# A new order of the instructions of the layer phase on every engine, and the normalised rows of the feed forward made by ScalarE

### Which function is being tuned?

```python
def attn_layer(x, Wqkv, qs, ksc, Wo):            # x: (1, 2048, 128), 16 heads of 64
    q, k, v = split(x @ Wqkv)
    q, k = l2norm(q) * qs, l2norm(k) * ksc
    q = q * cos * scale + rotate_half(q) * sin * scale
    k = k * cos / scale + rotate_half(k) * sin / scale
    out = local_attention(q, k, v)               # windows of 32, softmax over 64 keys
    return out.reshape(b, n, 1024) @ Wo

def ffn_layer(x, g, bln, W1, b1, W2, b2):        # 341 hidden columns
    mu, var = x.mean(-1), x.var(-1)
    xn = (x - mu) / sqrt(var + 1e-05) * g + bln
    a, gate = split(xn @ W1 + b1)
    return a * gelu(gate) @ W2 + b2

x = x + layernorm(causal_attention(layernorm(x)))
y = layernorm(x)
for i in range(6):
    y = attn_layer(shift_tokens(y), ...) + y
    y = ffn_layer(shift_tokens(y), ...) + y
out = x + layernorm(y)
```

### What was edited?

The normalised rows of the feed forward, `(x - mu) * rstd`, were made by four VectorE instructions. Now VectorE makes one small tile, `fbias = -mu * rstd`, and ScalarE makes the rows as `scale * x + bias`. The order of the work changes on every engine. TensorE has `values` at the head of the next slot, `turn_qk(., 0)` behind `project(n, 0)`, and the feed forward's steps one slot later or elsewhere in the slot. VectorE has the division by the denominators (`soft_out`) at the end of the slot of the sums and not at the head of the next, and `normalise(., 0)` at the head of the next slot. GpSimd has the power ahead of the table, and the sine product of k ahead of that of q. ScalarE has the halo a slot earlier in its own count, behind the probabilities, and the shift for the feed forward in slot 3.

The diff, without the declarations of the new semaphore `f_bias`; 8 columns of indentation are taken off:

```diff
@@ -845,6 +845,7 @@
     stats = sb("stats", [P, 4, 6])
     mv = sb("mv", [P, 4, 2])
     frstd = sb("frstd", [P, 4])
+    fbias = sb("fbias", [P, 4])
     xr = sb("xr", [P, 4, P])
     xn = sb("xn", [P, BANK])
     gate = [sb(f"gate{j}", [FW[0], BANK]) for j in range(NF)]
...
@@ -1066,13 +1067,13 @@
                 for k, on in enumerate(live):
                     n = count_of(l, c, k)
                     if 0 in on:
-                        make_table(n, l, tile_at(c, k, 0), parity(k, 0))
                         power(n)
                     if k == 3 and 1 in fed:
                         ffn_power(ffn_count(l, c, 1))
                     if 0 in on:
+                        make_table(n, l, tile_at(c, k, 0), parity(k, 0))
+                        sines(n, 1, parity(k, 0))
                         sines(n, 0, parity(k, 0))
-                        sines(n, 1, parity(k, 0))
 
             g.wait_ge(consts_loaded, 16 * CONSTS)
             run_slots(g, chunk)
@@ -1128,10 +1129,10 @@
             def denominators(n):
                 v.wait_ge(exped, done(n))
                 v.tensor_reduce(den[:], ssx[:], AX.X, ALU.add).then_inc(den_made, 1)
-
-            def soft_out(n):
                 v.wait_ge(den_made, done(n))
                 v.reciprocal(rden[:], den[:]).then_inc(rden_made, 1)
+
+            def soft_out(n):
                 v.wait_ge(rden_made, done(n))
                 v.wait_ge(pt_full, done(n - 1))
                 v.tensor_tensor(probs[:], ssx[:], rden[:].unsqueeze(2).broadcast_to([P, G, 2 * WINDOW]),
@@ -1155,12 +1156,11 @@
                 v.wait_ge(f_mv, done(f))
                 v.tensor_scalar(frstd[:], mv[:, :, 1], LN_EPS, None, ALU.add).then_inc(f_eps, 1)
 
-            def ffn_rows(f):
+            def ffn_bias(f):
                 v.wait_ge(f_rstd, done(f))
-                for k in range(4):
-                    last = v.tensor_scalar(xr[:, k, :], f_bank[0][:, k * P:(k + 1) * P], mv[:, k, 0:1],
-                                           frstd[:, k:k + 1], ALU.subtract, ALU.mult)
-                last.then_inc(f_rows, 1)
+                v.wait_ge(f_rows, done(f - 1))
+                v.scalar_tensor_tensor(out=fbias[:], in0=mv[:, :, 0], scalar=-1.0, in1=frstd[:],
+                                       op0=ALU.mult, op1=ALU.mult).then_inc(f_bias, 1)
 
             def hidden(f, j):
                 v.wait_ge(val_full[j], done(f))
@@ -1180,18 +1180,15 @@
                 f, mlp = ffn_count(l, c, 2), 2 in fed
                 for k, on in enumerate(live):
                     n = count_of(l, c, k)
-                    if 3 in on:
-                        soft_out(n - 3)
+                    if mlp and k == 3:
+                        add_ffn(f, place_of(c, 2))
                     if 4 in on:
                         add_stream(n - 4, tile_at(c, k, 4))
                     if 1 in on:
+                        normalise(n - 1, 0, parity(k, 1))
                         cosines(n - 1, 0, parity(k, 1))
-                    if mlp and k == 1:
-                        hidden(f, 1)
-                    if mlp and k == 2:
-                        hidden(f, 2)
-                    if mlp and k == 3:
-                        add_ffn(f, place_of(c, 2))
+                    if mlp and k in (1, 2):
+                        hidden(f, k)
                     if 1 in on:
                         normalise(n - 1, 1, parity(k, 1))
                     if 0 in on:
@@ -1206,15 +1203,15 @@
                         add_products(n - 1, 1)
                     if k == 3 and 1 in fed:
                         ffn_stats(f + 1)
-                    if 0 in on:
-                        normalise(n, 0, parity(k, 0))
-                    if k == 3 and 1 in fed:
-                        ffn_rows(f + 1)
+                    if 2 in on:
+                        denominators(n - 2)
                     if mlp and k == 0:
                         v.wait_ge(ffn_loaded, 16 * FFN_LOADS * ffn_layers(l, c))
                         hidden(f, 0)
+                    if k == 3 and 1 in fed:
+                        ffn_bias(f + 1)
                     if 2 in on:
-                        denominators(n - 2)
+                        soft_out(n - 2)
 
             run_slots(v, chunk)
 
@@ -1295,6 +1292,14 @@
                 a.activation(sx[half:P, :], Z[half:P, bass.ds(place * BANK, BANK)],
                              ACT.Copy).then_inc(f_shifted, 1)
 
+            def ffn_rows(f):
+                a.wait_ge(f_bias, done(f))
+                a.wait_ge(f_back, done(f - 1))
+                for k in range(4):
+                    last = a.activation(xr[:, k, :], f_bank[0][:, k * P:(k + 1) * P], ACT.Identity,
+                                        bias=fbias[:, k:k + 1], scale=frstd[:, k:k + 1])
+                last.then_inc(f_rows, 1)
+
             def ffn_scale(f):
                 a.wait_ge(f_back, done(f))
                 a.wait_ge(val_full[NF - 1], done(f - 1))
@@ -1313,36 +1318,39 @@
                     n = count_of(l, c, k)
                     if 0 in on:
                         shift_tile(n, l, c, tile_at(c, k, 0), k)
-                    if mlp and k == 0:
-                        ffn_shift(n - 5, f, place_of(c, 2))
                     if 3 in on:
                         take_v(n - 3, parity(k, 3))
                         exps(n - 3)
                     if 4 in on:
                         take_o(n - 4)
+                    if 0 in on:
+                        copy_qk(n, 0, parity(k, 0))
                     if mlp and k == 1:
                         gelu(f, 0)
                     if 2 in on:
                         take_q(n - 2)
                     if 0 in on:
-                        copy_qk(n, 0, parity(k, 0))
                         square_qk(n, 0)
+                    if mlp and k == 1:
+                        gelu(f, 1)
+                    if k == 3 and 1 in fed:
+                        ffn_shift(n - 4, f + 1, place_of(c, 1))
                     if mlp and k == 2:
                         gelu(f, 2)
-                    if 2 in on:
-                        halo(n - 2, parity(k, 2))
-                    if mlp and k == 1:
-                        gelu(f, 1)
+                    if mlp and k == 0:
+                        ffn_rows(f)
                     if 2 in on:
                         take_k(n - 2, parity(k, 2))
                     if mlp and k == 0:
                         a.wait_ge(ffn_loaded, 16 * FFN_LOADS * ffn_layers(l, c))
                         ffn_scale(f)
                     if 0 in on:
+                        square_qk(n, 1)
                         copy_qk(n, 1, parity(k, 0))
-                        square_qk(n, 1)
                     if 3 in on:
                         take_pt(n - 3)
+                    if 1 in on:
+                        halo(n - 1, parity(k, 1))
 
             start_ahead(a, "scalar")
             a.wait_ge(inits, 4)
@@ -1463,16 +1471,33 @@
                 f, mlp = ffn_count(l, c, 2), 2 in fed
                 for k, on in enumerate(live):
                     n = count_of(l, c, k)
+                    if 4 in on:
+                        values(n - 4, parity(k, 4))
                     if 0 in on:
                         if first_of_layer(c, k, 0):
                             pe.wait_ge(w_loaded[0], (l + 1) * 16)
                         project(n, 0, k)
+                    if mlp and k < 3 and 3 in on:
+                        pe.wait_ge(sc_taken, done(n - 3))
+                    if mlp and k == 0:
+                        ffn_turn(f)
+                    if mlp and k == 1:
+                        pe.wait_ge(ffn_loaded, 16 * FFN_LOADS * ffn_layers(l, c))
+                        feature(f, 0)
+                    if 2 in on:
+                        turn_qk(n - 2, 0)
+                    if mlp and k == 3:
+                        if 3 in on:
+                            pe.wait_ge(sc_taken, done(n - 3))
+                        ffn_out(f)
                     if 4 in on:
                         if first_of_layer(c, k, 4):
                             pe.wait_ge(wo_loaded, (l + 1) * 16)
                         project_out(n - 4)
                     if mlp and k == 1:
                         feature(f, 1)
+                    if mlp and k == 2:
+                        feature(f, 2)
                     if 2 in on:
                         turn_qk(n - 2, 1)
                     if 0 in on:
@@ -1498,21 +1523,6 @@
                         if first_of_layer(c, k, 2):
                             pe.wait_ge(w_loaded[2], (l + 1) * 16)
                         project(n - 2, 2, (k - 2) % XS)
-                    if 3 in on:
-                        values(n - 3, parity(k, 3))
-                    if 2 in on and (mlp and k < 3 or k == 3 and 1 in fed):
-                        pe.wait_ge(sc_taken, done(n - 2))
-                    if mlp and k == 2:
-                        ffn_out(f)
-                    if k == 3 and 1 in fed:
```

(16 more changed lines are left out.)

### What did one profiled run look like?

One profiled execution on the slowest core, in us unless ns is written; L12 is line 12 of the kernel. 1 busy time (PEld: TensorE's weight loads), 2 busy tenths in 40 slices (PEclk: granted clock), 3 DMA queues, 4 the chain that ended last, 5 costly groups with the idle time before them and its releaser, 6 DMA issues. The chain is left out here.

```text
span 2350.0 us, 54287 instructions
## 1 busy us (share of the span) xinstructions
PE 2163.6 (92%) x21396; PEld 1330.1 (57%) x21396; DVE 2005.9 (85%) x2768; ACT 1742.3 (74%) x2070; POOL 1135.5 (48%) x507
## 2 busy tenths in 40 slices
PE   5899999995699999999999999999999999999994
PEld 2333332323366666666666666666666666666662
DVE  6579899704799999999999999999999999999984
ACT  2345565693588888888888888888888888888872
POOL 1000000002666666666666666666656666666640
PEclk7789999997899999999999999999999999999998
DMA  5200000002011111101111111111111101111000
GB/s 140 57 12 13 11 12 6 1 1 88 19 38 37 28 46 54 39 28 36 57 37 41 34 46 46 37 38 33 51 46 37 38 28 54 48 35 41 28 29 27
DMA packets 54852, 87.97 MB, mean 37 GB/s; under 512 B 16265, under 2 KB 37575, under 8 KB 54599
## 3 DMA queue, kind: packets, MB, share of 16 engines
q1 hardware_dynamic: 54599, 84.46, 12.9%
HBM read 29.51 MB, written 4.19 MB: 14 GB/s over the span
## 5 line engine op out<-in xcount | busy, mean ns | idle before, releaser
L968 POOL TENSOR_TENSOR prod_s<-qk_n,tab 128x1024 f32<-128x1024 f32 x192 | 456.1, 2376 | 538.8 <-DVE qk_n L1103 538.8
L1363 PE MATMUL pj<-wqkv_sb,xs 128*128 128x512 f32 x1152 | 562.3, 611 | 14.0 <-ACT xs L1230 7.2
L1052 POOL TENSOR_TENSOR rnorm<-ssum,minus_half 128x32 f32<-128x32 f32 x96 | 521.9, 5436 | 32.8 <-DVE ssum L1097 29.2
L524 ACT ACTIVATE probs<-st 128x1024 f32<-128x1024 f32 (+3 forms) x320 | 272.6, 894 | 207.3 <-PE st L612 104.7
L453 DVE TENSOR_REDUCE mpart<-sc 128x1 f32<-128x512 f32 (+3 forms) x640 | 347.5, 602 | 80.2 <-PE sc L589 51.8
L1363 PEld LDWEIGHTS pj<-wqkv_sb,xs 128*128 128x128 f32 x1152 | 197.5, 191 | 167.0 <-issue 149.9
L1091 DVE TENSOR_REDUCE ssum<-squares 128x16 f32<-128x1024 f32 x192 | 228.5, 1210 | 36.2 <-ACT squares L1241 34.6
L1117 DVE TENSOR_TENSOR prod_c<-prod_c,prod_s 128x1024 f32<-128x1024 f32 x192 | 234.6, 1222 | 3.3
L1110 DVE TENSOR_TENSOR prod_c<-qk_n,tab 128x1024 f32<-128x1024 f32 x192 | 233.1, 1214 | 0.1
L1255 ACT ACTIVATE qbd<-tb 64x1024 f32<-64x1024 f32 x192 | 195.2, 1017 | 50.5 <-PE tb L1372 49.4
L1391 PEld LDWEIGHTS sb<-kt,qbd 128*64 128x64 f32 x6144 | 205.1, 145 | 46.6 <-issue 46.6
(11 more groups left out here) (133 smaller groups left out, 3832.7 us busy)
## 6 DMA issues: line engine op xcount, KB each, us to landing
v_odd<-v_even SPq DMA_DIRECT2D x96, 384.0 KB, 3.5
v_odd<-v_even SPq DMA_DIRECT2D x96, 128.0 KB, 3.4
wqkv_sb<-in_L_ffn_Wqkv_dram SPq DMA_DIRECT2D x18, 512.0 KB, 3.7
q_rows<-q_parts SPq DMA_DIRECT2D x48, 96.0 KB
k_rows<-k_parts SPq DMA_DIRECT2D x12, 384.0 KB
wo_sb<-in_L_ffn_Wo_dram SPq DMA_DIRECT2D x6, 512.0 KB, 4.1
rot<-const_rot_dram SPq DMA_DIRECT2D x1, 2048.0 KB, 9.1
w_sb<-in_L_ffn_W_dram SPq DMA_DIRECT2D x6, 341.0 KB
```

What stands on the lines that cost most here:

```text
L524: a.activation(probs[n % 2][:, 2 * r:2 * r + 2, off:BANK], st_bank[r][:, :, off:BANK], ACT.Exp, scale=float(DK) ** -0.5).then_inc(exp_done ...
L968: eng.tensor_tensor(dst[:, :, ::-1, :], src, table.broadcast_to([P, HEADS, 2, DIM_HEAD // 2]), ALU.mult).then_inc(sin_done[p], 1)
L1052: g.tensor_tensor(rnorm[:].rearrange("p k h -> p (k h)"), ssum[:].rearrange("p k h -> p (k h)"), minus_half[:, 0:2 * HEADS], ALU.pow).then ...
L1363: last = pe.matmul(pj[:, r * BANK:(r + 1) * BANK], xs[s][:], wqkv_sb[:, cols], start=True, stop=True)
```

### What were the times without the change?

| | |
|---|---|
| median of 3 runs | 2352.11 us (2350.71 to 2353.52) |
| profiled execution, its own time | 2354.17 us |
| span of its profile | 2350.0 us |
| busy share of the span | PE 92%, DVE 85%, ACT 74%, POOL 48% |
| busy in 1600 to 1800 us (in the layers) | PE 192.80, DVE 187.55, ACT 169.31, POOL 129.36 us of 200 |
| granted TensorE clock in that stretch | 0.98 |
| sine product on POOL (L968) | 192 times, mean 2376 ns |

### What was expected?

TensorE and VectorE together bound the layers. Removing 2.3 us of hole and 1.65 us of echo per chunk, less 0.5 us given back, gains 3.4 us in some 22 to 24 chunks: 2276 us predicted, range 2250 to 2335 us.

### What happened to the run time?

Change in run time: -2.4%.

The kernel after takes 2297.01 us (median of 4 runs, 2288.99 to 2298.84) against 2351.41 us before in the same comparison: 54.4 us less, a ratio of 0.9756 with a 95% interval of 0.9743 to 0.977. The profiled executions have spans of 2294.1 and 2350.0 us.

The account below looks back on a forecast made before the run.

Parts of the forecast that it names:

- one stop of 2.3 us: TensorE, slot 0 of each chunk: stops 2.31 us ahead of the turn of the probabilities, waiting for VectorE's Z.
- a forecast of 76: Whole kernel: 2276 us predicted; gain put at 75 to 82 us over some 22 to 24 chunks.
- taking the rows off VectorE: VectorE, ahead of Z: 0.9 us waiting for the root and 1.4 us making rows per chunk; rows go to ScalarE.
- the other moves shift work by a fraction of a slot and remove nothing: Rest of the reordering, apart from rows and division: claimed to remove nothing; no size given.
- The division relative to Z: VectorE: probabilities divided ahead of Z and the next normalisation, so the turn should find them ready; no separate size.
- 71.4 us for a chunk: Chunk length before the change, from 28 row instructions, so 7 chunks, in 500 us.
- 1.65 us of slow clock: TensorE behind the stop: turn, mask and scores together 1.65 us longer, read as a lower granted clock.
- not 3.4: Predicted gain of 3.4 us in each of some 22 to 24 chunks.
- 67.4 us for the chunk without the stop: Chunk without the hole and its echo: 71.4 - 2.3 - 1.65 = 67.4 us.
- The 0.5 us that it gave back: Per chunk, given back as VectorE nearly sets the pace: about 65.5 us work, perhaps 1 us waiting.
- the 0.2 of the forecast: VectorE: the one small instruction left after the rows move, some 0.2 us.
- The feared way: VectorE waits 1.3 us for GpSimd's power or q sine product in 96 slots: 125 us added, about 2395 us.

### Why was the prediction right in direction, and where it missed?

**The main cause.** Before, TensorE ran without a visible gap except for one stop of 2.3 us in each chunk of four slots: it could not turn the probabilities before VectorE had made them and then taken Z, the sum of the output projection and the stream, out of the PSUM tile that the turn writes; VectorE was late with both. After, that stop is gone, and one of 0.44 us for ScalarE has come. With the slow clock that followed the stop in 14 of 21 chunks, the regular chunk falls from 70.51 to 67.54 us. It is the new order of the instructions that removes the stop, not the move of the rows to ScalarE: with the new order and the rows still on VectorE the kernel takes 2299.1 us, against 2297.0. The forecast named the stop and its place. The measured gain is 54.4 us (2351.4 to 2297.0) against a forecast of 76, inside the range.

**Which part of the change does it: a wrong step.** The forecast gave the credit to taking the rows off VectorE and said that "the other moves shift work by a fraction of a slot and remove nothing". The runs show the reverse. With the rows back on VectorE in the new order the kernel takes 2299.1 us, the same within the intervals. With the rows moved alone, in the old order, it takes 2383.9 us, 32 us more than before. The stop for Z did shrink, from 2.3 to 0.8 us, so the forecast read VectorE's lateness rightly; but TensorE then stops 2.4 us for rows that pass through GpSimd, VectorE and ScalarE in turn. It is the order that gains, and only as a whole. VectorE's and GpSimd's new order in the old kernel gave 2345.7 us, 8 us less, and a chunk of 70.3 us: the stop for Z shrank to 0.2 us, but TensorE stopped 1.7 and 1.1 us ahead of the feed forward's matmuls for VectorE to empty the scores. The new kernel with the normalisation and GpSimd's order put back gave 2339.4 us, 12 us less than before, and a chunk of 69.25 us: TensorE stopped 1.47 us for the rows. Each part alone moves the stop to another place; together they are worth 54 us, not 20. How the orders fit is read from the text of the kernel and these waits: that of TensorE puts the next projection ahead of the feed forward's matmuls, so that the scores have been taken by then; that of VectorE brings the bias and the probabilities ahead of a normalisation; that of GpSimd keeps its sine products out of the way. TensorE's and ScalarE's orders were not taken apart, so what each of them is worth is not shown.

**The division relative to Z.** The forecast said that the division of the probabilities moves ahead of Z. It had always been directly ahead of Z; what moved behind both is a normalisation of 1.2 us.

**The size of the chunk's gain.** The forecast took 71.4 us for a chunk by counting instructions in 500 us, and counted 1.65 us of slow clock in each. The starts of the slots show 71.0 us in most chunks and 69.4 to 69.5 us in about every third, in which the stop is there but no slow slot behind it. Behind one stop the granted clock was 0.62 and then 0.69 for 5 us, so part of the time was at 1.2 GHz; behind another, of 2.4 us, the turn of the probabilities took 1.06 us as at full speed. The mean gain is 2.97 us a chunk, not 3.4: some 1.0 us of slow clock (1.55 us in two chunks of three) and 1.9 us of stop (2.35 less the new one of 0.44). The forecast's 67.4 us for the chunk without the stop is near the measured 67.54 in part by luck: the 71.4 it starts from is 0.9 us too long, and the 3.95 us it takes off are 1.0 too many. The 0.5 us that it gave back because VectorE would nearly set the pace did not show; VectorE is busy for 63.5 us of the chunk, not 65.5, although the instruction left there, the bias, takes 0.51 us and not the 0.2 of the forecast.

**The term that was missing.** Most of the 22 us between the forecast and the measured gain is lost where the loop of the layers turns back, of which the forecast had nothing. There TensorE stops for 1.2 to 2.0 us, starts 64 short matmuls and stops again in their middle for 1.3 to 1.7 us with nothing to wait for. Behind two of the four turns it then runs at a granted clock of 0.50, that is 1.2 GHz. The four turns cost 2.75, 3.56, 7.04 and 4.57 us, 17.9 in all; before, the turn cost nothing that can be seen. Writing the same matmuls at the end of the loop body, in the same sequence of instructions, gives 2280.1 us, 71.9 us below the kernel before in the same comparison, and turns that cost 0.2 us. So the new order of the text, with the product of the values as the first thing behind the turn, asks for 128 instructions within 1.9 us where the old one asked for a projection, 8 instructions in 1.7 us. Leaving out the weight loads that stand at the same place left a loss of 2.6 to 2.9 us in each turn (2293.6 us), so they are not the cause. The Trainium skill, page "Runtime: NRT & Kernel Launch", section "Instruction fetch mechanics", says that a taken branch to a target outside the fetched window has to wait for a fetch; the trace agrees as far as the two stops go, while with a projection behind the turn none can be seen. That the stops are instruction fetches is inferred, from three things: the run that moved them, the hole inside a row of matmuls, and the profile's DMA queue `instruction`. It moves 180 blocks of 16384 bytes with the product of the values behind the turn and 176 without, one more for each turn, and the second stop ends 1.4 to 1.6 us after a block does at all four. No record says which engine a block is for.

**The feared way.** The strongest way to slower was that VectorE would wait for GpSimd's power or sine product in every slot. It hardly does: in the whole kernel it waits 7.5 us for the power and 2.3 us for the sine product. The real danger on that engine was another: in the kernel before, with VectorE's order changed and GpSimd's kept, the time was 2452.6 us, as the two engines blocked each other; GpSimd's new order added to it gave 2345.7 us.

### What carries over to other kernels?

When an engine without gaps has one stop per round, name what it waits for and then ask where the wait goes if that comes earlier: here four partial changes closed or shrank the stop and opened another, and only the whole new order brought the 54 us. In a hardware loop, look at what stands first behind the turn on the fullest engine; here a dense row of short instructions did better at the end of the body than at its head, by 17 us. When a tiny instruction on VectorE takes several times its usual length, as the bias did here (1.88 us in place of 0.5), look at what GpSimd does at that time.

### What did the runs show of the hardware that was not expected?

GpSimd and VectorE block each other for whole instructions. Against GpSimd's sine product (2.37 us alone), VectorE's normalisation took 2.73 or 3.38 us in place of 1.22, a clamp of 32 numbers per partition 2.29 in place of 0.18 (in the old kernel with VectorE's and GpSimd's new order), the bias 1.88 in place of 0.5, the division 2.07 in place of 1.22. The normalisation that took 2.73 us ended 1.1 us after the sine product: it waited for its end and then took its own time. The reductions over the squares kept their length within 0.2 us. The other way, the sine product took 3.41 us beside VectorE's cosine product, and the root of 4 numbers 1.95 in place of 1.0 beside a normalisation. GpSimd's long power, of 32 numbers per partition, held up nothing: VectorE's timeline of the kernel before, during a power that ran from 1604.58 to 1610.01 us:

```profile
1606.80 1.21 DVE L1117 TENSOR_TENSOR prod_c<-prod_c,prod_s 128x1024 f32<-128x1024 f32 x1
1607.93 1.22 DVE L1110 TENSOR_TENSOR prod_c<-qk_n,tab 128x1024 f32<-128x1024 f32 x1
1609.19 1.23 DVE L1117 TENSOR_TENSOR prod_c<-prod_c,prod_s 128x1024 f32<-128x1024 f32 x1
```

The Trainium skill, page "SBUF — State Buffer", section "SBUF: two separate sides", describes an exclusive lock on ports that the two share, held for the whole instruction, also by a VectorE instruction with two inputs in SBUF against a GpSimd one that reads SBUF. The trace agrees for the sine products; for the power of 5.43 us it does not, as these two additions and the product between them read two SBUF inputs at full speed beside it, and the measurement decides. In the change this contention falls: the division's mean went from 1.67 to 1.22 us in 1500 to 2000 us, which is 43 us of VectorE's time over 96 tiles (an estimate), more than the rows saved.

The second finding is the turn of the loop of the layers on TensorE: two stops and at two turns of four the lower clock, up to 7 us for one turn, decided by what the first instructions behind it are.
